# Spike counts added straight into a residual kept times five, in a two-layer cross-attention and feed-forward kernel

## The chip, the cores and the metric

The kernel runs on all eight cores of one Trainium2 chip. The metric is the device time of the slowest core, in microseconds (us), lower is better. A profile is one execution of the program, taken by the hardware profiler; unless said otherwise, rows are those of core 0, the slowest of that execution. PE is TensorE (PEld its weight loads), DVE is VectorE, ACT is ScalarE, POOL is GpSimd, SP is SyncE, and L767 is line 767 of the kernel.

## What is computed

`x` has 2 x 2048 rows of 512 numbers, and four layers are added to it one after the other, each on the normalised rows:

```python
x = x + cross_attention_16_heads(layernorm(x), ctx)          # layer 0, attention
x = x + spike_counts(square(relu(layernorm(x) @ W_fc.T)) @ W_proj.T) / 5
x = x + cross_attention_1_head(layernorm(x), ctx)            # softmax(q k) v, v with a bias bv
x = x + (layernorm(x) @ CB.T) * (SCB / 127) + bias
```

The second line is a spiking neuron run for five steps: `mem = 0.9 * mem + y - reset`, with a spike when `mem > 1`. As `y` is the same in every step, the number of spikes (0 to 5) depends on `y` alone and is the number of five thresholds that `y` exceeds. `layernorm` subtracts the mean and divides by the root of variance plus eps, with eps = 1e-5.

## The kernel before

Each core has 512 rows, as four tiles t of 128 rows (`x_rows[:, t]`, 128 x 512, float32, in SBUF), and all the weights. Matmuls of precision are made of three products of split operands: each float32 tile is cut into a rounded part (`_hi`, made by a cast on ACT) and a rest (`_lo`, made by a subtraction on DVE or POOL), and `split_matmul` (L91 to L93) multiplies hi by hi, lo by hi and hi by lo. Every engine has a queue of its own, worked off in order; the engines meet by semaphores only, and the order of each queue is written out by hand.

Stages: layer 0's attention (to about 90 us of the span; within it, for layer 1, the keys and the values, `values1`, L666 to L670, where the bias row `bv_rows` is added to a product in PSUM); normalisation "b" (to 97 us); the hidden stage (97 to 164 us), where for each of 16 hidden tiles f PE makes `psum_fc` (psum_o and psum_q in turn), ACT applies relu (L538), DVE squares (L748, `sq_done`), ACT makes `h_hi` (L544) and DVE `h_lo` (L607), while POOL makes the weights' rests (L343) and PE projects the tiles already done into `psum_rows`, one bank for each t. `hidden(f)` on PE (L1005) waits for `sq_done` of tile f - 2, as the two share a bank. In the loop on DVE (L746 to L752) the tiles 1 to 7 of f are also given a small step on other data (`query_bias_step`).

Then comes the tail, whose order stands in four lists: `TAIL_PE`, `TAIL_ACT`, `TAIL_DVE`, `TAIL_POOL` (L60 to L79). There the last eight hidden tiles are projected for t = 0 to 3, and each tile goes through `neurons` (the spikes, L754 to L773), `stats_c`, `rstd_c` (POOL), `apply_c`, `turn_c` (transposes on PE, hi on ACT, lo on DVE), `scores`, `softmax`, `turn_p`, `values`, `middle` (adds layer 1's attention to `x_rows`, L801), the same normalisation "d", `linear` and `finish` (adds the last product, L813) and the store. `neurons` is three parts in the list of DVE, with parts of other tiles between them. Each part holds up to two steps n, and each step is two instructions, one for each half of the columns:

```python
n == 0:   count  = (y > threshold[0])                  # TENSOR_SCALAR, L764
n 1 to 4: count  = (y > threshold[n]) + count          # SCALAR_TENSOR_TENSOR, L767
n == 5:   x_rows = count * (1 / 5) + x_rows            # SCALAR_TENSOR_TENSOR, L771
```

So a tile takes twelve instructions: two, eight and two. A step waits for the one before on the same half (`spikes[half]`); the two halves lie between each other, so that this wait ends in time. Also touched: `inverse_std` on POOL (L345), which adds eps; `linear_weights` on POOL (L409), which divides the scales by 127 (L412), multiplies the last four weight tiles (L416), which ACT then casts (L447) and POOL subtracts (L343); `add_bias` on POOL (L421, L426), which adds the bias row to `x_rows` after normalisation "d".

Of the kernel before, what the change touches and what calls it, by code (L numbers as in the profile page):

```python
# [136 lines left out]
def cross_attention_ffn_twice(nc, ctx, dram, out):  # L137
    def sb(name, shape, dt=F32, stack=ctx):
        return stack.enter_context(nc.sbuf_tensor(name, shape, dt))
# [49 lines left out]
    cb_hi, cb_lo = pair("cb", [P, KT, D])  # L189
    count = sb("count", [P, 2, D])  # L190
    probs1 = sb("probs1", [P, 2, CTX])
# [41 lines left out]
    h_hi_done, h_lo_done, proj_done, y_filled = sem("h_hi_done"), sem("h_lo_done"), sem("proj_done"), sem("y_filled")  # L233
    spikes, x2_ready = [sem("spikes0"), sem("spikes1")], sem("x2_ready")

    turn_filled, turn_hi_done, turn_lo_done = (
# [101 lines left out]
    def _(pool):  # L338
# [6 lines left out]
        def inverse_std(n, t):  # L345
            i = norm_index[n]
            pool.wait_ge(mean_var_done[n], t + 1)
            nc.gpsimd.tensor_scalar(var_eps[:, i, t:t + 1], mean_var[:, i, t, 1:2], EPS, None,  # L348
                                    ALU.add).then_inc(var_eps_done[n], 1)
            pool.wait_ge(var_eps_done[n], t + 1)  # L350
            nc.gpsimd.tensor_tensor(rstd[:, i, t:t + 1], var_eps[:, i, t:t + 1], minus_half[:],
                                    ALU.pow).then_inc(rstd_done[n], 1)
# [56 lines left out]
        def linear_weights(_):  # L409

            pool.wait_ge(rows_loaded["scb"], 16)
            nc.gpsimd.tensor_scalar(scb_rows[:], scb_rows[:], 1.0 / 127.0, None, ALU.mult).then_inc(scb_divided, 1)  # L412
            pool.wait_ge(scb_divided, 1)
            for j in range(len(WEIGHTS) - KT, len(WEIGHTS)):
                pool.wait_ge(raw_loaded[j % RAW_RING], 16 * (j // RAW_RING + 1))
                nc.gpsimd.tensor_tensor(raw[:, j % RAW_RING], raw[:, j % RAW_RING], scb_rows[:], ALU.mult  # L416
                                        ).then_inc(cb_scaled, 1)
            for j in range(len(WEIGHTS) - KT, len(WEIGHTS)):
                weight_lo(j)

        def add_bias(t):  # L421

            pool.wait_ge(xn_ready["d"], t + 1)
            if t == 0:
                pool.wait_ge(rows_loaded["bias"], 16)
            nc.gpsimd.tensor_tensor(x_rows[:, t], x_rows[:, t], bias_rows[:], ALU.add).then_inc(biased, 1)  # L426
# [151 lines left out]
    def _(dve):  # L578
# [87 lines left out]
        def values1(j):  # L666
            dve.wait_ge(v1_filled, j + 1)
            if j == 0:
                dve.wait_ge(rows_loaded["bv1"], 16)
            nc.vector.tensor_tensor(v1_rows[:, j], psum_q[0:HK], bv_rows[0:HK], ALU.add).then_inc(v1_biased, 1)  # L670

# [58 lines left out]
        def query_bias_step(e):  # L730
# [12 lines left out]
            else:  # L743
                nc.vector.tensor_tensor(bqk_lo[:], bqk[:], bqk_hi[:].bitcast(F32), ALU.subtract).then_inc(bqk_step, 1)

        for f in range(NF):  # L746
            dve.wait_ge(relu_done, f + 1)
# [3 lines left out]
            if 1 <= f <= KT + 2:  # L751
                query_bias_step(f - 1)  # L752

        def neurons(t, part):  # L754

            for n in range(2 * part, 2 * part + 2):
                for half in range(2):
                    cols = slice(half * D // 2, (half + 1) * D // 2)
                    c, y, before = count[:, t % 2, cols], psum_rows[:, t, cols], LIF_STEPS * t
                    if n == 0:  # L760
                        dve.wait_ge(y_filled, t + 1)
                        if t >= 2:
                            dve.wait_ge(x2_ready, 2 * (t - 1))
                        nc.vector.tensor_scalar(c, y, thresholds[0], None, ALU.is_gt).then_inc(spikes[half], 1)  # L764
                    elif n < LIF_STEPS:
                        dve.wait_ge(spikes[half], before + n)
                        nc.vector.scalar_tensor_tensor(out=c, in0=y, scalar=thresholds[n], in1=c,  # L767
                                                       op0=ALU.is_gt, op1=ALU.add).then_inc(spikes[half], 1)
                    else:
                        dve.wait_ge(spikes[half], before + LIF_STEPS)  # L770
                        nc.vector.scalar_tensor_tensor(out=x_rows[:, t, cols], in0=c, scalar=1.0 / LIF_STEPS,  # L771
                                                       in1=x_rows[:, t, cols], op0=ALU.mult, op1=ALU.add
                                                       ).then_inc(x2_ready, 1)  # L773

# [34 lines left out]
        def finish(t):  # L809
            dve.wait_ge(biased, t + 1)  # L810
            for i, cols in enumerate(out_parts(t)):
                dve.wait_ge(f_filled, t + i + 1)
                nc.vector.tensor_tensor(x_rows[:, t, cols], out_bank(t, i), x_rows[:, t, cols], ALU.add  # L813
                                        ).then_inc(out_ready[t], 1)

# [322 lines left out]
```

## Time and profile before

| | us |
|---|---|
| median of 3 runs (lowest, highest) | 228.41 (228.05, 228.5) |
| the profiled execution's own time | 229.56 |
| its span, slowest core (core 0) | 228.0 |
| spans of the eight cores | 224.6 to 228.0 |
| mean granted TensorE clock of the eight cores | 0.954 to 0.970 |
| PE busy, of the span of core 0 | 202.8 (89%) |
| DVE busy | 138.6 (61%) |
| POOL busy | 112.1 (49%) |
| ACT busy | 90.7 (40%) |

The span runs from the first to the last instruction; the execution's own time is 1.56 us longer. A granted clock of 1.00 is 2.4 GHz, 0.50 is 1.2 GHz. In a timeline an instruction's busy time overlaps that of its follower a little, so steps are best read from start to start; "x2" is two instructions in one row. What stands in brackets is how long the engine was idle before the row, and whose end it then followed.

### The profile page before, as it was taken

The page shows a single profiled execution, that of the slowest core. Times are in us where ns is not written, and L with a number is a line of the kernel's source. Part 1 is how long each engine was busy: PE and PEld are TensorE (multiplying, and loading weights), DVE is VectorE, ACT ScalarE, POOL GpSimd, SP SyncE. Part 2 cuts the span into 40 slices and gives each one's busy share as a digit, 9 for nine tenths or more (in the row PEclk, how much of TensorE's full clock was granted, in tenths as well). Part 3 has the DMA queues.
Part 4 walks back from the last instruction along what each step waited for, and adds up shares of the span by engine and source line. Part 5 has one row for each costly group of instructions (what it writes and reads, how often), then busy time and mean ns, then how long its engine had stood idle before and what let it go on. Part 6 is the DMA issues. An engine that isn't in the chain of part 4 may idle for free.

```text
span 228.0 us, 3734 instructions; the slowest of 8 cores (224.6 to 228.0 us)
## 1 busy us (share of the span) xinstructions
PE 202.8 (89%) x1012; PEld 161.2 (71%) x1012; DVE 138.6 (61%) x266; ACT 90.7 (40%) x250; POOL 112.1 (49%) x132
## 2 busy tenths in 40 slices
PE   0099999697999998899999999999999997699975
PEld 0095768366765847798888888888888885697765
DVE  6467477749693419927655542235549889746762
ACT  0086588657554010456755544454440112202210
POOL 5454158935446303379877764459773001203350
PEclk9999999889999999999999999999999999855999
DMA  5998001203700300015565455520000000000013
GB/s 109 266 342 232 1 1 50 92 0 111 304 4 3 92 0 0 0 49 166 164 179 142 138 139 133 150 90 0 0 3 0 0 1 3 0 1 0 0 48 139
DMA packets 9236, 17.97 MB, mean 79 GB/s; under 512 B 1280, under 2 KB 1664, under 8 KB 9088
## 3 DMA queue, kind: packets, MB, share of 16 engines
q1 hardware_dynamic: 9216, 17.73, 27.0%
q8 instruction: 9, 0.15, 0.3%
q14 instruction: 11, 0.09, 0.1%
HBM read 16.68 MB, written 1.05 MB: 78 GB/s over the span
## 4 chain that ended last, share of the span: by engine, by line
PE 70%; DVE 13%; issue 8%; DMA 3%; ACT 3%; POOL 1%; SPq 1%; DVEq 0%; ACTq 0%; POOLq 0%
PE psum_rows L91 11%; PE psum_rows L93 11%; PE psum_rows L92 11%; PE psum_q L93 5%; PE psum_q L92 5%; PE psum_q L91 5%; PE psum_o L91 3%; PE psum_o L93 3%; PE psum_o L92 3%; DMA x_rows<-x 3%; PE psum_o L913 2%; PE psum_o L916 2%; PE psum_tr L1055 2%; DVE minus_max L645 2%; DVE stats L581 2%
## 5 line engine op out<-in xcount | busy, mean ns | idle before, releaser
L492 ACT ACTIVATE exps<-psum_rows,bias_max 128x154 f32<-128x154 f32 x64 | 24.1, 390 | 15.5 <-DVE bias_max L648 14.6
L348 POOL TENSOR_SCALAR var_eps<-mean_var 128x1 f32<-128x1 f32 x16 | 3.5, 218 | 54.0 <-DVE mean_var L586 54.0
L386 POOL TENSOR_TENSOR probs<-exps,inv_sum 128x512 f32<-128x512 f32 x16 | 16.7, 1041 | 23.5 <-DVE inv_sum L683 21.9
L343 POOL TENSOR_TENSOR fc_lo<-raw,fc_hi 128x512 fp32r<-128x512 f32 x16 | 22.0, 1383 | 9.6 <-ACT fc_hi L447 9.6
L91 PE MATMUL psum_rows<-pr_hi,h_hi 128*128 128x512 f32 x64 | 25.4, 396 | 0.0
L93 PE MATMUL psum_rows<-pr_hi,h_lo 128*128 128x512 f32 x64 | 25.0, 391 | 0.0
L92 PE MATMUL psum_rows<-pr_lo,h_hi 128*128 128x512 f32 x64 | 24.9, 389 | 0.0
L343 POOL TENSOR_TENSOR pr_lo<-raw,pr_hi 128x512 fp32r<-128x512 f32 x16 | 21.6, 1356 | 6.5 <-ACT pr_hi L447 6.5
L607 DVE TENSOR_TENSOR h_lo<-hidden_rows,h_hi 128x512 fp32r<-128x512 f32 x16 | 14.9, 934 | 13.4 <-ACT h_hi L544 13.4
L645 DVE TENSOR_REDUCE minus_max<-psum_rows 128x4 f32<-128x616 f32 x16 | 12.8, 798 | 10.2 <-PE psum_rows L93 10.2
L655 DVE COPY pt<-psum_tr 128x512 f32<-128x512 f32 (+1 forms) x20 | 13.0, 685 | 5.1 <-PE psum_tr L903 5.0
L555 ACT CAST xt_hi<-psum_tr 128x512 fp32r<-128x512 f32 x8 | 4.7, 587 | 28.0 <-PE psum_tr L1055 28.0
L835 PE MATMUL psum_tr<-ident,xn 128*128 128x128 f32 x24 | 4.4, 326 | 12.5 <-DVE xn L594 12.5
L91 PE MATMUL psum_rows<-k_hi,q_hi 128*128 128x308 f32 x32 | 11.5, 360 | 4.3 <-DVE q_lo L607 4.0
L93 PEld LDWEIGHTS psum_rows<-pr_hi,h_lo 128*128 128x128 f32 x64 | 12.0, 188 | 2.8
L748 DVE SCALAR_TENSOR_TENSOR hidden_rows<-psum_o,hidden_rows 128x512 f32<-128x512 f32 x8 | 5.5, 690 | 13.9 <-ACT hidden_rows L538 13.9
L544 ACT CAST h_hi<-hidden_rows 128x512 fp32r<-128x512 f32 x16 | 9.9, 621 | 9.9 <-DVE hidden_rows L748 9.9
L92 PEld LDWEIGHTS psum_rows<-pr_lo,h_hi 128*128 128x128 f32 x64 | 12.0, 188 | 2.6
L91 PE MATMUL psum_o<-xt_hi,fc_hi 128*128 128x512 f32 (+1 forms) x36 | 13.5, 374 | 0.4 <-DVE hidden_rows L748 0.4
L91 PEld LDWEIGHTS psum_rows<-pr_hi,h_hi 128*128 128x128 f32 x64 | 12.0, 188 | 2.5
L91 PE MATMUL psum_q<-xt_hi,fc_hi 128*128 128x512 f32 (+1 forms) x36 | 13.3, 370 | 0.0
L93 PE MATMUL psum_q<-xt_hi,fc_lo 128*128 128x512 f32 (+1 forms) x36 | 13.3, 370 | 0.0
(160 smaller groups left out, 560.5 us busy)
## 6 DMA issues: line engine op xcount, KB each, us to landing
raw<-weights SPq DMA_DIRECT2D x44, 256.0 KB, 2.8
x_rows<-x SPq DMA_DIRECT2D x4, 256.0 KB, 4.2
wk_sb<-wk SPq DMA_DIRECT2D x2, 512.0 KB, 7.1
wv_sb<-wv SPq DMA_DIRECT2D x2, 512.0 KB, 8.0
wq_sb<-wq SPq DMA_DIRECT2D x1, 1024.0 KB, 10.3
out<-x_rows SPq DMA_DIRECT2D x3, 256.0 KB, 3.4
bv_rows<-bv SPq DMA_DIRECT2D x1, 256.0 KB, 10.0
scb_rows<-scb SPq DMA_DIRECT2D x1, 256.0 KB, 5.3
```

Source lines behind the costliest of these rows:

```text
L91: nc.tensor.matmul(out, stat[0], mov[0], start=start, stop=False)
L92: nc.tensor.matmul(out, stat[0], mov[1], start=False, stop=False)
L93: return nc.tensor.matmul(out, stat[1], mov[0], start=False, stop=stop)
L343: nc.gpsimd.tensor_tensor(lo, raw[:, j % RAW_RING], hi.bitcast(F32), ALU.subtract).then_inc(w_lo_done, 1)
L386: nc.gpsimd.tensor_tensor(first, tile[:, :, 0:P], scale.to_broadcast([P, GH, P]), ALU.mult)
L492: ins = nc.scalar.activation(exps[:, s % 2, h * CTX:(h + 1) * CTX], score_slot(s)[:, h // 2, (h % 2) * CTX:(h % 2 + 1) * CTX], ACT.Exp, bi ...
L544: nc.scalar.copy(h_hi[:, f % HELD], hidden_rows[:, f % 3]).then_inc(h_hi_done, 1)
L555: nc.scalar.copy(to, view(psum_turn[n])).then_inc(turn_hi_done[n], 1)
L607: nc.vector.tensor_tensor(to, source, hi.bitcast(F32), ALU.subtract).then_inc(done, 1)
L645: nc.vector.tensor_reduce(minus_max[:, s], score_slot(s).rearrange("p a (h c) -> p a h c", h=2), AX_X, ALU.max, negate=True).then_inc(max_ ...
L655: nc.vector.tensor_copy(pt[0:SIZE[b], (NB * g + b) % PT_RING], bank(turn)[0:SIZE[b]]).then_inc(tr_done, 1)
L748: nc.vector.scalar_tensor_tensor(out=hidden_rows[:, f % 3], in0=psum_fc[f % 2][:], scalar=0.0, in1=hidden_rows[:, f % 3], op0=ALU.max, op1 ...
```

## The change

A residual of five times x is kept from the spikes on. Within the loop of the hidden tiles, DVE multiplies `x_rows[:, t]` by five (tiles f = 7 to 10, for t = 0 to 3). Each spike step then adds its comparison to `x_rows` itself, ten instructions for a tile, and the buffer `count` and the step with 1/5 are gone. A row of five times x has five times the mean and 25 times the variance, so eps of the normalisations "c" and "d" is multiplied by 25; layer 1's values and their bias are multiplied by five on DVE, the last bias by five on POOL, and `finish` multiplies by 1/5.

```diff
--- before.py
+++ after.py
@@ -187,7 +187,6 @@
     h_hi, h_lo = pair("h", [P, HELD, ROWS])
     hidden_rows = sb("hidden_rows", [P, 3, ROWS])
     cb_hi, cb_lo = pair("cb", [P, KT, D])
-    count = sb("count", [P, 2, D])
     probs1 = sb("probs1", [P, 2, CTX])
     pt1_hi, pt1_lo = pair("pt1", [HK, 2, 2, P])
     xd = sb("xd", [P, 2, D])
@@ -232,6 +231,7 @@
     fc_filled, relu_done, sq_done = sem("fc_filled"), sem("relu_done"), sem("sq_done")
     h_hi_done, h_lo_done, proj_done, y_filled = sem("h_hi_done"), sem("h_lo_done"), sem("proj_done"), sem("y_filled")
     spikes, x2_ready = [sem("spikes0"), sem("spikes1")], sem("x2_ready")
+    x1_scaled, bv_scaled, bias_scaled = sem("x1_scaled"), sem("bv_scaled"), sem("bias_scaled")
 
     turn_filled, turn_hi_done, turn_lo_done = (
         {n: sem(f"turn_{what}_{n}") for n in "cpd"} for what in ("filled", "hi_done", "lo_done"))
@@ -344,8 +344,9 @@
 
         def inverse_std(n, t):
             i = norm_index[n]
+            eps = EPS * (LIF_STEPS ** 2 if n in "cd" else 1)
             pool.wait_ge(mean_var_done[n], t + 1)
-            nc.gpsimd.tensor_scalar(var_eps[:, i, t:t + 1], mean_var[:, i, t, 1:2], EPS, None,
+            nc.gpsimd.tensor_scalar(var_eps[:, i, t:t + 1], mean_var[:, i, t, 1:2], eps, None,
                                     ALU.add).then_inc(var_eps_done[n], 1)
             pool.wait_ge(var_eps_done[n], t + 1)
             nc.gpsimd.tensor_tensor(rstd[:, i, t:t + 1], var_eps[:, i, t:t + 1], minus_half[:],
@@ -410,6 +411,8 @@
 
             pool.wait_ge(rows_loaded["scb"], 16)
             nc.gpsimd.tensor_scalar(scb_rows[:], scb_rows[:], 1.0 / 127.0, None, ALU.mult).then_inc(scb_divided, 1)
+            pool.wait_ge(rows_loaded["bias"], 16)
+            nc.gpsimd.tensor_scalar(bias_rows[:], bias_rows[:], float(LIF_STEPS), None, ALU.mult).then_inc(bias_scaled, 1)
             pool.wait_ge(scb_divided, 1)
             for j in range(len(WEIGHTS) - KT, len(WEIGHTS)):
                 pool.wait_ge(raw_loaded[j % RAW_RING], 16 * (j // RAW_RING + 1))
@@ -422,7 +425,7 @@
 
             pool.wait_ge(xn_ready["d"], t + 1)
             if t == 0:
-                pool.wait_ge(rows_loaded["bias"], 16)
+                pool.wait_ge(bias_scaled, 1)
             nc.gpsimd.tensor_tensor(x_rows[:, t], x_rows[:, t], bias_rows[:], ALU.add).then_inc(biased, 1)
 
         parts = {"weights": linear_weights, "rstd_c": lambda t: inverse_std("c", t),
@@ -664,10 +667,13 @@
                                         ALU.add).then_inc(k1_done, 1)
 
         def values1(j):
-            dve.wait_ge(v1_filled, j + 1)
             if j == 0:
                 dve.wait_ge(rows_loaded["bv1"], 16)
-            nc.vector.tensor_tensor(v1_rows[:, j], psum_q[0:HK], bv_rows[0:HK], ALU.add).then_inc(v1_biased, 1)
+                nc.vector.tensor_scalar(bv_rows[0:HK], bv_rows[0:HK], float(LIF_STEPS), None, ALU.mult).then_inc(bv_scaled, 1)
+                dve.wait_ge(bv_scaled, 1)
+            dve.wait_ge(v1_filled, j + 1)
+            nc.vector.scalar_tensor_tensor(out=v1_rows[:, j], in0=psum_q[0:HK], scalar=float(LIF_STEPS), in1=bv_rows[0:HK],
+                                           op0=ALU.mult, op1=ALU.add).then_inc(v1_biased, 1)
 
         def folded_lo(r):
             part = slice(2 * r, 2 * r + 2)
@@ -743,6 +749,10 @@
             else:
                 nc.vector.tensor_tensor(bqk_lo[:], bqk[:], bqk_hi[:].bitcast(F32), ALU.subtract).then_inc(bqk_step, 1)
 
+        def residual_times_steps(t):
+
+            nc.vector.tensor_scalar(x_rows[:, t], x_rows[:, t], float(LIF_STEPS), None, ALU.mult).then_inc(x1_scaled, 1)
+
         for f in range(NF):
             dve.wait_ge(relu_done, f + 1)
             nc.vector.scalar_tensor_tensor(out=hidden_rows[:, f % 3], in0=psum_fc[f % 2][:], scalar=0.0,
@@ -750,27 +760,22 @@
             product_lo(h_hi_done, f + 1, h_lo[:, f % HELD], hidden_rows[:, f % 3], h_hi[:, f % HELD], h_lo_done)
             if 1 <= f <= KT + 2:
                 query_bias_step(f - 1)
+            if KT + 3 <= f < KT + 3 + T:
+                residual_times_steps(f - KT - 3)
 
         def neurons(t, part):
 
-            for n in range(2 * part, 2 * part + 2):
+            for n in range(2 * part, min(2 * part + 2, LIF_STEPS)):
                 for half in range(2):
                     cols = slice(half * D // 2, (half + 1) * D // 2)
-                    c, y, before = count[:, t % 2, cols], psum_rows[:, t, cols], LIF_STEPS * t
                     if n == 0:
                         dve.wait_ge(y_filled, t + 1)
-                        if t >= 2:
-                            dve.wait_ge(x2_ready, 2 * (t - 1))
-                        nc.vector.tensor_scalar(c, y, thresholds[0], None, ALU.is_gt).then_inc(spikes[half], 1)
-                    elif n < LIF_STEPS:
-                        dve.wait_ge(spikes[half], before + n)
-                        nc.vector.scalar_tensor_tensor(out=c, in0=y, scalar=thresholds[n], in1=c,
-                                                       op0=ALU.is_gt, op1=ALU.add).then_inc(spikes[half], 1)
+                        dve.wait_ge(x1_scaled, t + 1)
                     else:
-                        dve.wait_ge(spikes[half], before + LIF_STEPS)
-                        nc.vector.scalar_tensor_tensor(out=x_rows[:, t, cols], in0=c, scalar=1.0 / LIF_STEPS,
-                                                       in1=x_rows[:, t, cols], op0=ALU.mult, op1=ALU.add
-                                                       ).then_inc(x2_ready, 1)
+                        dve.wait_ge(spikes[half], (LIF_STEPS - 1) * t + n)
+                    nc.vector.scalar_tensor_tensor(out=x_rows[:, t, cols], in0=psum_rows[:, t, cols], scalar=thresholds[n],
+                                                   in1=x_rows[:, t, cols], op0=ALU.is_gt, op1=ALU.add
+                                                   ).then_inc(spikes[half] if n < LIF_STEPS - 1 else x2_ready, 1)
 
         def stats_c(t):
             dve.wait_ge(x2_ready, 2 * (t + 1))
@@ -810,8 +815,8 @@
             dve.wait_ge(biased, t + 1)
             for i, cols in enumerate(out_parts(t)):
                 dve.wait_ge(f_filled, t + i + 1)
-                nc.vector.tensor_tensor(x_rows[:, t, cols], out_bank(t, i), x_rows[:, t, cols], ALU.add
-                                        ).then_inc(out_ready[t], 1)
+                nc.vector.scalar_tensor_tensor(out=x_rows[:, t, cols], in0=x_rows[:, t, cols], scalar=1.0 / LIF_STEPS,
+                                               in1=out_bank(t, i), op0=ALU.mult, op1=ALU.add).then_inc(out_ready[t], 1)
 
         parts = {"neurons": neurons, "stats_c": stats_c, "apply_c": lambda t: norm_apply("c", t),
                  "turn_c": lambda t: turn_rows("c", t), "softmax": softmax, "turn_p": turn_p, "middle": middle,
```

## Rows read from the trace of the kernel before

**Rows 1.** Windows, core 0: busy of PE, PEld, DVE, ACT, POOL; clock, DMA.

```profile
97.00:169.40 72.40, 72.04 (x333) 59.12 (x332) 34.36 (x39) 37.86 (x67) 52.46 (x39) 1.00 0.39 106
169.40:187.20 17.80, 17.80 (x91) 15.00 (x90) 15.69 (x44) 1.65 (x4) 4.07 (x6) 1.00 0.00 0
187.20:197.50 10.30, 6.95 (x47) 5.70 (x46) 9.93 (x28) 1.80 (x5) 1.56 (x4) 1.00 0.01 2
197.50:211.10 13.60, 13.59 (x45) 11.60 (x46) 7.27 (x17) 2.77 (x8) 3.11 (x7) 0.50 0.00 1
```

**Rows 2.** Timeline of VectorE, tile 3: start, us [idle before, releaser].

```profile
187.25 0.69 DVE L782 TENSOR_TENSOR xt_lo<-psum_tr,xt_hi 128x512 fp32r<-128x512 f32 x1 [0.86 <-ACT xt_hi L555]
...
193.21 0.75 DVE L771 SCALAR_TENSOR_TENSOR x_rows<-count,x_rows 128x256 f32<-128x256 f32 x2
193.88 0.68 DVE L782 TENSOR_TENSOR xt_lo<-psum_tr,xt_hi 128x512 fp32r<-128x512 f32 x1
...
196.71 0.55 DVE L594 TENSOR_SCALAR xn<-x_rows,mean_var,rstd 128x512 f32<-128x512 f32 x1
```

**Rows 3.** Groups of VectorE instructions by form, from 97 us on.

```profile
L767 DVE SCALAR_TENSOR_TENSOR count<-psum_rows,count 128x256 f32<-128x256 f32 x32 | 11.3, 411 | 0.0
...
L764 DVE TENSOR_SCALAR count<-psum_rows 128x256 f32<-128x256 f32 x8 | 3.0, 419 | 2.8 <-PE psum_rows L93 2.8
...
L771 DVE SCALAR_TENSOR_TENSOR x_rows<-count,x_rows 128x256 f32<-128x256 f32 x8 | 3.0, 412 | 0.0
```

**Rows 4.** Timelines of GpSimd, ScalarE and VectorE: last weights, then tile 0.

```profile
157.96 5.96 POOL L416 TENSOR_TENSOR raw<-raw,scb_rows 128x512 f32<-128x512 f32 x4 [0.21 <-POOL scb_rows L412]
...
166.07 2.18 ACT L447 CAST cb_hi<-raw 128x512 fp32r<-128x512 f32 x4
...
180.07 0.69 DVE L782 TENSOR_TENSOR xt_lo<-psum_tr,xt_hi 128x512 fp32r<-128x512 f32 x1 [0.66 <-ACT xt_hi L555]
```

**Rows 5.** Timeline of TensorE, the two waits that VectorE ends late.

```profile
194.81 0.31 PE L91 MATMUL psum_q<-m_hi,xt_hi 128*128 128x154 f32 x1 [0.94 <-DVE xt_lo L782]
...
197.51 1.09 PE L1055 MATMUL psum_tr<-ident,xn 128*128 128x128 f32 x4 [0.93 <-DVE xn L594]
```

**Rows 6.** Timelines of VectorE and GpSimd in the tail, side by side.

```profile
217.49 1.34 DVE L594 TENSOR_SCALAR xd<-x_rows,mean_var,rstd 128x512 f32<-128x512 f32 x1 [0.65 <-POOL rstd L351]
...
217.28 1.27 POOL L426 TENSOR_TENSOR x_rows<-x_rows,bias_rows 128x512 f32<-128x512 f32 x1
```

**Rows 7.** Timelines around hidden tiles 10 and 11: VectorE, GpSimd, TensorE.

```profile
150.71 0.69 DVE L748 SCALAR_TENSOR_TENSOR hidden_rows<-psum_o,hidden_rows 128x512 f32<-128x512 f32 x1 [3.17 <-ACT hidden_rows L538]
152.27 1.15 DVE L607 TENSOR_TENSOR h_lo<-hidden_rows,h_hi 128x512 fp32r<-128x512 f32 x1 [0.87 <-ACT h_hi L544]
153.51 0.69 DVE L748 SCALAR_TENSOR_TENSOR hidden_rows<-psum_q,hidden_rows 128x512 f32<-128x512 f32 x1
155.07 1.31 DVE L607 TENSOR_TENSOR h_lo<-hidden_rows,h_hi 128x512 fp32r<-128x512 f32 x1 [0.87 <-ACT h_hi L544]
...
151.56 4.26 POOL L343 TENSOR_TENSOR fc_lo<-raw,fc_hi 128x512 fp32r<-128x512 f32 x3 [2.35 <-ACT fc_hi L447]
...
155.30 0.39 PE L91 MATMUL psum_q<-xt_hi,fc_hi 128*128 128x512 f32 x1
```

**Rows 8.** Timeline of TensorE and VectorE at hidden tile 2, where TensorE did wait.

```profile
101.41 0.69 DVE L748 SCALAR_TENSOR_TENSOR hidden_rows<-psum_o,hidden_rows 128x512 f32<-128x512 f32 x1 [3.62 <-ACT hidden_rows L538]
102.35 0.47 PE L91 MATMUL psum_o<-xt_hi,fc_hi 128*128 128x512 f32 x1 [0.36 <-DVE hidden_rows L748]
```

**Rows 9.** Timelines of VectorE, GpSimd and TensorE where the values of layer 1 start.

```profile
69.06 0.69 DVE L670 TENSOR_TENSOR v_rows<-psum_q,bv_rows 77x512 f32<-77x512 f32 x1
...
69.27 1.04 POOL L386 TENSOR_TENSOR probs<-exps,inv_sum 128x512 f32<-128x512 f32 x1 [0.55 <-DVE inv_sum L683]
...
70.88 0.63 PE L903 MATMUL psum_tr<-ident,probs 128*128 128x128 f32 x4 [0.18 <-issue]
```

**Rows 10.** Window of core 2, its low clock (columns as above).

```profile
191.80:208.90 17.10, 16.36 (x59) 14.27 (x60) 11.04 (x26) 3.03 (x9) 3.58 (x7) 0.50 0.01 1
```

## The prediction, made before the changed kernel was run

> **What bounds the kernel now.** I read the windows by stage first, then the timelines of PE and DVE next to each other, and last the spans and clocks of the cores. From 97 to 187 us PE is busy all the time (72.04 of 72.40 us and 17.80 of 17.80) at a granted clock of 1.00, with DVE busy 34.36 and 15.69 us beside it: only what delays PE counts there. Between 187.2 and 197.5 us it is the other way round: DVE is busy 9.93 of 10.30 us and PE 6.95. From 197.5 to 211.1 us PE is full again (13.59 of 13.60), but at a clock of 0.50, its lower level of 1.2 GHz [rows 1]. So the change touches a DVE that sets the pace for some 10 us and is covered elsewhere, and the clock falls just behind those 10 us.
>
> **The spikes.** Ten instructions replace twelve for each tile. Per instruction nothing gets dearer by the rows: comparison and add into `count` takes 411 ns, the lone comparison 419, the last add into `x_rows` 412 [rows 3]; the new form has the operands of the first (one in PSUM, one in SBUF). Start to start the dropped pair costs 193.88 - 193.21 = 0.67 us [rows 2]. Four tiles would give 2.7 us, but a tile's gain counts only where DVE itself is late:
> - Tiles 0 to 2: the shortened last part is followed in DVE's queue by something that waits for others. Tile 0 is followed, after its statistics, by the comparison of tile 1, which waits for PE (all 2.8 us of idle time of that group are waits for `psum_rows`) [rows 3]. Tile 1 is followed by `turn_c` of tile 0, which already waits 0.66 us for ACT's `xt_hi` [rows 4]; tile 2 by `turn_c` of tile 1, which waits 0.86 us for the same [rows 2]. These idle times grow by 0.67 us each. Gain 0; it would be more only if PE, full at that time, were earlier.
> - Tile 3: no idle time stands between 187.25 us and `xn` at 196.71 [rows 2]. The pair at 193.21 goes, so `turn_c` of tile 2, the statistics, GpSimd's root and `xn` of tile 3 all come 0.67 us sooner. PE waits for just these two: 0.94 us for `xt_lo`, and until 197.51 us (0.93 us) for `xn` [rows 5]. The first wait shrinks to 0.27, the second keeps its length but ends 0.67 us sooner, and PE, full afterwards, passes this on to the end. **Gain 0.67 us.** Late next is PE itself.
>
> **The residual times five.** Four TENSOR_SCALAR of 128x512, SBUF to SBUF, in the hidden stage. Alone such a one takes 0.55 us [rows 2]; beside an add of GpSimd, which began 0.21 us sooner, it took 1.34 and ended 0.28 us behind it [rows 6]. So DVE and GpSimd exclude each other here.
> - Tiles f = 7 to 9: each is queued behind `h_lo`, where DVE then idles about as long as it did before the square at 150.71 (3.17 us) [rows 7]. Cover enough for even 1.34 us, cost 0; without that cover it would be what follows.
> - Tile f = 10 has no cover. `h_lo` ends at 153.42, the square of tile 11 starts at 153.51, and GpSimd has three subtractions in a row, 151.56 to 155.82 [rows 7]. `h_lo` took 1.15 instead of the 0.69 of other tiles, so it slipped in between the first and the second. The multiplication then waits for the second, whose end I put a third of 4.26 us ahead of the last: 155.82 - 1.3 = 154.5. It would end 0.28 us later, the square of tile 11 starts near 154.75 and ends at 155.4. PE goes on 0.25 us behind such an end (101.41 + 0.69 = 102.10 to 102.35 [rows 8]), so at 155.7, against 155.30 now [rows 7]: 0.4 us. Then ACT and DVE run late with tile 12. GpSimd's steps are rough; if the multiplication meets a free moment (0.55 us) the square ends at 154.7 and PE loses nothing. If the next `h_lo` also waits behind GpSimd, as the one at 155.07 did for 1.31 us [rows 7], tiles 14 and 15 lose as much again. Bounds 0 and 1.2 us. **I take 0.3 us**, near the single collision.
>
> **The values of layer 1.** One TENSOR_SCALAR of 77x512 comes ahead of the add at 69.06 us, at most 0.55 us by the row above [rows 2, 9]; the add becomes a SCALAR_TENSOR_TENSOR of the same operands. DVE's own lateness is covered, since `v_hi` is only wanted later. But GpSimd's normalisation of the last weights starts at 69.27 [rows 9] and would meet the new instruction. Its result is what PE transposes at 70.88, with 0.18 us of idle time just before, and PE is full after that. Bounds: 0 (GpSimd is first) and 0.3 us (GpSimd held until 69.6). **I take 0.15 us**, the middle.
> The Trainium skill, page "SBUF — State Buffer", section "Who interferes with whom", says that the one that comes second is blocked fully until the first has finished. By that rule this term would be the upper end, 0.3 us, and the whole sum 0.15 us worse.
>
> **The rest.** Scaling the bias is one more instruction on GpSimd ahead of the four multiplications that end at 157.96 + 5.96 = 163.92 us; such an instruction takes 1.3 to 1.5 us, and ACT starts the casts at 166.07, all four ready by then [rows 4]. Cost 0, with 0.7 us to spare; past that, one cast waits while the product that needs it comes over 40 us later. `finish` keeps its size and its operands (PSUM and SBUF) and only turns into the form of `hidden_rows`, 0.69 us for 512 columns [rows 8]: 0, give or take 0.02 us. Eps is a constant: 0. No DMA and no queue of SP changes.
>
> **The sum.** -0.67 + 0.30 + 0.15 = -0.22 us: the profiled execution of 229.56 us would take 229.34, and the median of the runs, 228.41, which is 1.15 us shorter for the same program, becomes 228.2. What a measurement of this kernel can tell from no change is about 0.2%, 0.46 us.
>
> **The rivals.**
> 1. *The collisions cost nothing or next to it* (below 0.2 us together), and the 0.67 us arrive: 227.7 to 227.9. For it speaks that GpSimd's times are rough and that the three earlier multiplications are covered; against it that `h_lo` next to the critical one is stretched twice [rows 7]. Chance 0.20.
> 2. *The clock.* It fell at 197.5 us, behind a stretch in which PE was busy 6.95 of 10.30 us [rows 1]. One of its waits there now shrinks by 0.67 us, so the fall may come later or the recovery sooner. Low stretches here are of two lengths, 13.6 us on core 0 [rows 1] and 17.1 on core 2 [rows 10]. At half clock a difference of 3.5 us is worth 1.7 of time: 228.2 - 1.7 = 226.5 where the slowest core gains one, and up to 1.7 more than forecast where it loses one, 229.9. If the clock did not fall at all, the 13.6 us would be bounded by DVE's 7.27 busy us and its waits; halfway is 3.2 us, 225.0. Against it: the windows of every core show the fall in this place, and PE will still wait for DVE there. Chance 0.14 for a gain, 0.02 for a loss.
> 3. *The hidden stage takes more than the tail gives*: slower. Place: the square of tile 11 at 153.51 us and its followers. The point from which it decides is where PE has lost 0.67 - 0.15 + 0.46 = 0.98 us there; at the upper bound of 1.2 the sum is +0.7, that is 229.1. For it: GpSimd goes on without a break with its multiplications to 163.92 [rows 4], now one instruction more, so each `h_lo` may collide; against it: from tile 13 on DVE has spare time. Chance 0.18.
> 4. *The change does less than it says*: the pair is gone from the queue, but something else holds `turn_c` of tile 2. Before, DVE came to it at 193.88 without idle time, so ACT's cast was ready by then [rows 2]; whether it is ready 0.67 us sooner no row of mine shows. In the extreme the gain is 0 and the costs stay: 228.4 + 0.45 = 228.9. Chance 0.02, counted with slower.
>
> **How the numbers follow.** The forecast (within 0.46 us of before, with its own range of 227.95 to 228.87) has 0.44. Faster: 0.20 + 0.14 = 0.34. Slower: 0.18 (rival 3) + 0.02 (a loss by the clock) + 0.02 (rival 4) = 0.22. The range leaves out the far half of the clock rival and the worst of the slower ones: 226.9 to 229.1, which takes in rivals 1 and most of 3.
>
> **What would show it.** In the profile after: ten comparisons for each tile, near 0.41 us; longer waits of DVE for ACT behind tiles 1 and 2 (1.3 and 1.5 us); PE's wait for `xt_lo` of tile 2 down to 0.3 us. In the hidden stage four multiplications, three near 0.55 us with no wait of PE behind them, and the fourth over 1 us with PE idle 0.3 to 0.4 us before hidden tile 13. Near 69 us GpSimd some 0.2 us later. The forecast is wrong if PE has no wait near 155 us (then faster), if it has several (then slower), or if the low clock on the slowest core has another length than 13.6 us.

## The result and the profile after

The changed kernel takes 228.07 us (median of 20 runs, 227.69 to 229.19), the kernel before 228.64 (20 runs, 228.05 to 229.34). The ratio is 0.9977, with a 95% interval of 0.9969 to 0.9986: 0.57 us faster, just clear of what can be measured. In a part of the executions of the experiments some cores had a granted clock of 0.81 up to about 180 us of the span, whatever the kernel, which adds some 14 us; times below are of undisturbed executions only (no core with a mean clock under 0.95), and where a kernel had none (e4, e7, e8, e11) its profile is read on undisturbed cores or by order of events.

The page of the slowest core after (core 2, own time of the execution 227.77 us):

```profile
span 226.0 us, 3730 instructions; the slowest of 8 cores (220.6 to 226.0 us)
...
PE 202.9 (90%) x1012; PEld 161.0 (71%) x1012; DVE 138.4 (61%) x263; ACT 90.5 (40%) x250; POOL 113.2 (50%) x133
```

And its group of comparisons, of all tiles in one (busy us, mean ns, idle us before and whose end ended it):

```profile
L776 DVE SCALAR_TENSOR_TENSOR x_rows<-psum_rows,x_rows 128x256 f32<-128x256 f32 x40 | 14.0, 412 | 3.5 <-PE psum_rows L93 3.5
```

40 comparisons, 10 for each tile, at 412 ns, as the first group of [rows 3] had it with 411: nothing got dearer, eight are fewer. By the 0.67 us of a pair that takes 2.7 us out of VectorE's queue; the kernel got a fifth of it. To compare executions whose cores start differently, I count from the square of hidden tile 10 (`hidden_rows`, 150.71 us on core 0 before [rows 7], 149.15 on core 2 after). The hidden stage on core 2 after, VectorE, GpSimd, TensorE:

```profile
149.15 0.69 DVE L758 SCALAR_TENSOR_TENSOR hidden_rows<-psum_o,hidden_rows 128x512 f32<-128x512 f32 x1 [2.83 <-ACT hidden_rows L541]
150.71 1.13 DVE L610 TENSOR_TENSOR h_lo<-hidden_rows,h_hi 128x512 fp32r<-128x512 f32 x1 [0.87 <-ACT h_hi L547]
151.76 1.52 DVE L754 TENSOR_SCALAR x_rows<-x_rows 128x512 f32<-128x512 f32 x1
153.20 0.68 DVE L758 SCALAR_TENSOR_TENSOR hidden_rows<-psum_q,hidden_rows 128x512 f32<-128x512 f32 x1
```

```profile
149.98 4.43 POOL L343 TENSOR_TENSOR fc_lo<-raw,fc_hi 128x512 fp32r<-128x512 f32 x3 [2.33 <-ACT fc_hi L450]
...
155.97 1.51 POOL L415 TENSOR_SCALAR bias_rows<-bias_rows 128x512 f32<-128x512 f32 x1
```

```profile
154.13 0.47 PE L91 MATMUL psum_q<-xt_hi,fc_hi 128*128 128x512 f32 x1 [0.24 <-DVE hidden_rows L758]
```

The multiplication of the last residual (L754, 151.76) is 1.52 us long. The one for tile 9, at 145.90 on the same core, took 0.41. GpSimd's third subtraction starts at 152.9, so the second ended there, and the multiplication ends at 151.76 + 1.52 = 153.28, just behind it. After that the square of tile 11 comes 4.05 us after the square of tile 10 instead of 2.80 [rows 7], and TensorE waits for it: the first matmul of hidden tile 13 starts 4.98 us after the square of tile 10 instead of 155.30 - 150.71 = 4.59, and the next follows it 0.08 us more slowly. From here on TensorE is 0.45 us late (its transposes of tile 0 in the tail stand at 28.43 instead of 27.99).

The tail on core 2, VectorE (answering to [rows 2, 4]) and TensorE's waits (to [rows 5]):

```profile
178.96 0.69 DVE L787 TENSOR_TENSOR xt_lo<-psum_tr,xt_hi 128x512 fp32r<-128x512 f32 x1 [1.26 <-ACT xt_hi L558]
...
183.87 0.74 DVE L776 SCALAR_TENSOR_TENSOR x_rows<-psum_rows,x_rows 128x256 f32<-128x256 f32 x2
185.79 0.69 DVE L787 TENSOR_TENSOR xt_lo<-psum_tr,xt_hi 128x512 fp32r<-128x512 f32 x1 [1.18 <-ACT xt_hi L558]
...
191.08 0.74 DVE L776 SCALAR_TENSOR_TENSOR x_rows<-psum_rows,x_rows 128x256 f32<-128x256 f32 x2
191.75 0.68 DVE L787 TENSOR_TENSOR xt_lo<-psum_tr,xt_hi 128x512 fp32r<-128x512 f32 x1
...
194.57 0.55 DVE L597 TENSOR_SCALAR xn<-x_rows,mean_var,rstd 128x512 f32<-128x512 f32 x1
```

```profile
189.48 0.63 PE L1060 MATMUL psum_tr<-ident,xn 128*128 128x128 f32 x4 [0.66 <-DVE xn L597]
...
192.68 0.31 PE L91 MATMUL psum_q<-m_hi,xt_hi 128*128 128x154 f32 x1 [0.27 <-DVE xt_lo L787]
...
195.37 0.86 PE L1060 MATMUL psum_tr<-ident,xn 128*128 128x128 f32 x4 [0.94 <-DVE xn L597]
```

The waits for ACT behind the shortened tiles 1 and 2 grew to 1.26 and 1.18 us, and TensorE's wait for `xt_lo` of tile 2 fell from 0.94 to 0.27. The transposes of tile 3 start at 195.37 - 149.15 = 46.22, against 197.51 - 150.71 = 46.80 before [rows 5, 7]: 0.58 us sooner, which is what the runs show. But -0.67 from tile 3 and +0.45 from the hidden stage would only make -0.22. Something gave 0.35 more. It stands in the row at 185.79: `turn_c` of tile 1 starts 36.64 after the square of hidden tile 10, and was at 187.25 - 150.71 = 36.54 before [rows 2], only 0.10 later, though the cast it waits for came 0.45 later. That cast of ACT, on core 0 before and on core 2 after:

```profile
186.21 0.59 ACT L555 CAST xt_hi<-psum_tr 128x512 fp32r<-128x512 f32 x1 [0.57 <-PE psum_tr L1055]
```

```profile
185.10 0.59 ACT L558 CAST xt_hi<-psum_tr 128x512 fp32r<-128x512 f32 x1 [0.57 <-PE psum_tr L1060]
```

Before, VectorE began at 187.25, 0.45 us behind the end of the cast (186.80), on all eight cores; after, at 185.79, 0.10 behind it (185.69). TensorE shows the same difference at the transposes of tile 2, which wait for VectorE's `xn`: 0.66 us after (189.48 above), and before

```profile
190.94 0.63 PE L1055 MATMUL psum_tr<-ident,xn 128*128 128x128 f32 x4 [0.99 <-DVE xn L594]
```

So VectorE ended three of TensorE's waits late before, and not just the two of [rows 5].

The values, near 69 us before and here at 67 (core 2; VectorE, GpSimd, TensorE), against [rows 9]:

```profile
67.45 0.42 DVE L672 TENSOR_SCALAR bv_rows<-bv_rows 77x512 f32<-77x512 f32 x1
```

```profile
67.73 1.04 POOL L387 TENSOR_TENSOR probs<-exps,inv_sum 128x512 f32<-128x512 f32 x1 [0.55 <-DVE inv_sum L689]
```

```profile
69.35 0.63 PE L908 MATMUL psum_tr<-ident,probs 128*128 128x128 f32 x4 [0.19 <-issue]
```

GpSimd's normalisation starts 0.28 us after the new instruction and has the 1.04 us it had before; TensorE's idle time ahead of its transposes is 0.19 instead of 0.18, and from them to the square of hidden tile 10 it is 149.15 - 69.35 = 79.80 us, against 150.71 - 70.88 = 79.83 before.

The view of the cores, though, holds the largest effect (span, mean granted clock):

```profile
core 0: 222.6 us, clock 0.992
core 1: 220.6 us, clock 1.000
core 2: 226.0 us, clock 0.962
core 3: 225.8 us, clock 0.962
core 4: 222.1 us, clock 0.992
core 5: 225.8 us, clock 0.955
core 6: 224.0 us, clock 0.970
core 7: 226.0 us, clock 0.962
```

Cores 0, 1 and 4 are 3.4 to 5.4 us shorter than the slowest. Their clock did not fall in the tail. Windows of core 2, then of core 0 over the same 13.70 us of its own span (columns as in group 1):

```profile
186.40:195.40 9.00, 6.64 (x46) 5.46 (x45) 8.68 (x26) 1.80 (x5) 1.56 (x4) 1.00 0.01 3
195.40:209.10 13.70, 13.70 (x46) 11.67 (x47) 7.23 (x17) 2.77 (x8) 3.47 (x7) 0.51 0.00 1
```

```profile
195.40:209.10 13.70, 11.31 (x63) 8.79 (x62) 10.91 (x24) 3.36 (x9) 5.08 (x9) 1.00 0.00 1
```

In these 13.70 us core 0's TensorE does 63 matmuls at a clock of 1.00, with 11.31 us busy, where core 2's does 46 and is busy throughout; VectorE, busy 10.91 us, is then what TensorE waits for. In the kernel before no core did this (means of 0.954 to 0.970); after, 49 of 160 (20 executions of eight cores) have a mean of 0.985 or more. It did not reach the time, as the kernel takes what its slowest core takes, and in each of the 20 executions that one had a clock of 0.955 or 0.962.

### The profile page after: what moved, and what is told of

Read it like the earlier page. It is cut to its first block, busy times and chain, and to the rows that moved or that the text cites. A ratio compares the mean times of both kernels' runs of the same rounds, so it can differ in the third digit from the quotient of the medians.

```text
span 226.0 us, 3730 instructions; the slowest of 8 cores (220.6 to 226.0 us)
## 1 busy us (share of the span) xinstructions
PE 202.9 (90%) x1012; PEld 161.0 (71%) x1012; DVE 138.4 (61%) x263; ACT 90.5 (40%) x250; POOL 113.2 (50%) x133
## 4 chain that ended last, share of the span: by engine, by line
PE 70%; DVE 12%; issue 7%; DMA 4%; ACT 3%; POOL 1%; SPq 1%; DVEq 0%; ACTq 0%; POOLq 0%
PE psum_rows L91 12%; PE psum_rows L92 11%; PE psum_rows L93 11%; PE psum_q L91 5%; PE psum_q L93 5%; PE psum_q L92 5%; DMA raw<-weights 4%; PE psum_o L91 3%; PE psum_o L93 3%; PE psum_o L92 3%; PE psum_o L918 2%; PE psum_o L921 2%; DVE minus_max L648 2%; DVE stats L584 2%; PE psum_tr L1060 2%
## 5 line engine op out<-in xcount | busy, mean ns | idle before, releaser
L776 DVE SCALAR_TENSOR_TENSOR x_rows<-psum_rows,x_rows 128x256 f32<-128x256 f32 x40 | 14.0, 412 | 3.5 <-PE psum_rows L93 3.5
```

Source lines behind the costliest of these rows:

```text
L776: nc.vector.scalar_tensor_tensor(out=x_rows[:, t, cols], in0=psum_rows[:, t, cols], scalar=thresholds[n], in1=x_rows[:, t, cols], op0=ALU. ...
```

## The experiments

**The multiplication at hidden tile 10.** The changed kernel with that multiplication issued elsewhere:

```diff
-            if KT + 3 <= f < KT + 3 + T:
-                residual_times_steps(f - KT - 3)
+            for t in {KT + 3: (0,), KT + 4: (1, 2), KT + 5: (3,)}.get(f, ()):
+                residual_times_steps(t)
```

> The changed kernel with the four multiplications of the residual issued at hidden tiles 7, 8, 8 and 9 instead of 7, 8, 9 and 10. Theory (the one at tile 10 collides with GpSimd and costs TensorE 0.45 us): TensorE's wait of 0.24 us before hidden tile 13 is gone, everything behind it comes 0.45 us sooner than in the changed kernel, about 227.6 us, 1.0 us below before. Rival (the wait is a step whose time the tail takes back, since VectorE paces the stretch behind it): the wait goes, but the last tile's transposes come at the same time as in the changed kernel, 228.1 us. If the multiplications in pairs collide at tile 8 instead, TensorE waits there and nothing is gained.

Core 1, VectorE and then TensorE:

```profile
148.65 0.69 DVE L758 SCALAR_TENSOR_TENSOR hidden_rows<-psum_o,hidden_rows 128x512 f32<-128x512 f32 x1 [2.84 <-ACT hidden_rows L541]
150.21 1.15 DVE L610 TENSOR_TENSOR h_lo<-hidden_rows,h_hi 128x512 fp32r<-128x512 f32 x1 [0.86 <-ACT h_hi L547]
151.45 0.69 DVE L758 SCALAR_TENSOR_TENSOR hidden_rows<-psum_q,hidden_rows 128x512 f32<-128x512 f32 x1
```

```profile
194.42 1.09 PE L1060 MATMUL psum_tr<-ident,xn 128*128 128x128 f32 x4 [0.93 <-DVE xn L597]
```

Between `h_lo` and the square of tile 11 there is nothing now, the square comes 2.80 after that of tile 10, no wait of TensorE follows, and the transposes of tile 3 stand at 45.77 instead of 46.22: 0.45 us, as the theory had it. The two multiplications at tile 8 collided with nothing that counts. Undisturbed times: 227.20 and 227.46 us. The same kernel was measured twice more:

> The kernel with the multiplications at tiles 7, 8, 8 and 9 again, next to the changed kernel on one chip. Theory: 0.45 us below the changed kernel, 1.0 us below before (the profile put the last tile's transposes 0.44 us sooner). Rival: the same as the changed kernel within 0.1 us.

> The kernel with the multiplications at tiles 7, 8, 8 and 9, without extra matmuls, a third time. Theory: 1.0 us below before, ratio 0.9955, since the profile put the last tile's transposes 1.0 us sooner than before. Rival: ratio 0.9977, that of the changed kernel.

e8 gave no undisturbed time; e12 gave 226.51 and 227.00, and the same 45.76 to 45.78 on five of its six undisturbed cores. The four times (median 227.1) lie 1.0 us below the changed kernel's median and 1.5 below before. The profile accounts for 0.45 and 1.0 of these; with four runs the rest is left open. One thing my theory did not foresee: of the undisturbed cores of e1, e8 and e12, 72 of 122 kept the clock in the tail, against 64 of 213 in the changed kernel (e7 below included), though TensorE's four waits there are as long. With fewer fallen cores the slowest of them may come out sooner; that this is the rest was not shown.

**The pair of tile 3, and the pair of tile 2, alone.** The kernel before with the fifth comparison left out for one tile (`LEAN`, 3 or 2), so that its spikes are counted wrong there, and its counts of waits adapted (not shown in this part of the edit):

```diff
+                    if t == LEAN and n == LIF_STEPS - 1:
+                        continue
```

> The kernel before, with the fifth threshold's comparison left out for tile 3 alone, so that VectorE issues one pair less (ten instead of twelve instructions) in that tile and nowhere else. Theory: this pair is on the path, the last tile's transposes for the third layer come 0.67 us sooner after the square of hidden tile 10 and the time falls by 0.67 us, to about 228.0. Rival (the gain of the change came from tile 2): below 0.2 us.

VectorE and TensorE on core 1:

```profile
149.62 0.69 DVE L749 SCALAR_TENSOR_TENSOR hidden_rows<-psum_o,hidden_rows 128x512 f32<-128x512 f32 x1 [3.17 <-ACT hidden_rows L539]
```

```profile
195.75 0.67 PE L1058 MATMUL psum_tr<-ident,xn 128*128 128x128 f32 x4 [0.93 <-DVE xn L595]
```

195.75 - 149.62 = 46.13 instead of 46.80: 0.67 us, and three undisturbed runs of 228.01, 228.20 and 228.76 us. The lateness of 0.45 us at `turn_c` of tile 1 was still there. On three of the eight cores of this profile the clock did not fall (20 of 50 undisturbed cores in all executions), so this pair is enough for that.

> The kernel before, with the fifth threshold's comparison left out for tile 2 alone. By my prediction the pair of tile 2 lies in front of a wait for ScalarE and gives nothing: 228.6. By the profile of the changed kernel VectorE began the split behind it 0.10 instead of 0.45 us after ScalarE's end, so the rival is 0.35 us, 228.3: the lateness belongs to the pair of tile 2.

VectorE and TensorE on core 4 (square of hidden tile 10 at 149.41):

```profile
185.60 0.69 DVE L785 TENSOR_TENSOR xt_lo<-psum_tr,xt_hi 128x512 fp32r<-128x512 f32 x1 [1.17 <-ACT xt_hi L556]
186.21 0.68 DVE L582 BATCH_NORM_STATS2 stats<-x_rows 128x6 f32<-128x512 f32 x1
187.34 0.18 DVE L587 BATCH_NORM_AGGREGATE mean_var<-stats 128x2 f32<-128x6 f32 x1 [0.46 <-DVE stats L582]
```

```profile
196.21 1.09 PE L1058 MATMUL psum_tr<-ident,xn 128*128 128x128 f32 x4 [0.93 <-DVE xn L595]
```

This was a surprise in two steps. `turn_c` of tile 1 (185.60) does start 0.10 us behind the cast, as after the change. But now the aggregation of the statistics (187.34) starts 0.46 us after them, where this took 0.11 us in the kernel before, and with it everything is where it was: 196.21 - 149.41 = 46.80. The ratio is 1.0002 (0.9955 to 1.0048), an interval too wide to tell 0.35 us from none; the rows tell it. So the pair of tile 2 is worth nothing, as I had said, and the lateness of 0.35 us is still there, but two instructions of VectorE further on.

**The lateness.** The kernel before with two tiny instructions more:

```diff
             if 1 <= f <= KT + 2:
                 query_bias_step(f - 1)
+            if f in (8, 9):
+                nc.vector.memset(spare[:], 0.0)
```

> The kernel before with two tiny VectorE instructions (fills of 128x1) added at hidden tiles 8 and 9, where VectorE idles. If the 0.45 us between ScalarE's end and VectorE's start at the split of tile 1 come from where in its stream of instructions VectorE then is (a fetch of instructions), the two extra ones move it: the lateness is gone from this place or stands at another. If it comes from the last add of tile 2 just before it, it stays 0.45 us, and the time is unchanged within 0.1 us either way unless the lateness moves off the path.

VectorE and TensorE on core 4 (square of tile 10 at 149.45):

```profile
184.39 0.96 DVE L774 SCALAR_TENSOR_TENSOR x_rows<-count,x_rows 128x256 f32<-128x256 f32 x2
185.64 0.69 DVE L785 TENSOR_TENSOR xt_lo<-psum_tr,xt_hi 128x512 fp32r<-128x512 f32 x1 [0.29 <-ACT xt_hi L556]
```

```profile
195.90 1.03 PE L1058 MATMUL psum_tr<-ident,xn 128*128 128x128 f32 x4 [0.94 <-DVE xn L595]
```

It went the other way: the second of the last two adds of tile 2 now starts late (the pair takes 0.96 us, where it had 0.75), in front of a wait for ACT that hides it. The transposes of tile 3 stand at 195.90 - 149.45 = 46.45, 0.35 us sooner, from two instructions *added*. So the lateness belongs to a place in VectorE's stream of instructions, not to an operation: with a pair less ahead of it (and the pair's waits, which no row shows) it moved two rows on, with two fills more it moved one row back. A fetch of instructions would do this. The DMA section of each of the three profiles shows one transfer of 0.01 MB here, up to 1 us behind the late row (at 187.9 us on core 0 before), on a queue that the profile calls `q14 instruction`. For which engine it is no row says, and that it is the cause was not shown. The change takes out and puts in instructions and waits ahead of that place, so it moves the lateness too; after it no row of this stretch shows any. On core 2 after such a transfer stands at 186.9 us, 1.1 behind the start of `turn_c` of tile 1, where VectorE had waited 1.18 us for ACT: a lateness inside this wait could not be seen. That it is there was not shown either.

**The clock.** Matmuls of old operands into a bank that nobody reads then, in front of what TensorE waits for (the lines changed in `TAIL_PE`, and the new part; the entry in the table of parts is left out here):

```diff
+        def warm(count):
+            for _ in range(count):
+                nc.tensor.matmul(psum_tr[:, 1], h_hi[:, 0, 0:P], pr_hi[:, 0], start=True, stop=True)
-           ("project", 3, 5, 8), ("turn_p", 0), ("scores", 1), ("turn_c", 2), ("values", 0), ("turn_p", 1),
-           ("scores", 2), ("turn_c", 3), ("values", 1), ("turn_p", 2), ("scores", 3), ("turn_d", 0), ("values", 2),
+           ("project", 3, 5, 8), ("turn_p", 0), ("scores", 1), ("warm", 2), ("turn_c", 2), ("values", 0), ("warm", 2), ("turn_p", 1),
+           ("warm", 1),           ("scores", 2), ("warm", 4), ("turn_c", 3), ("values", 1), ("turn_p", 2), ("scores", 3), ("turn_d", 0), ("values", 2),
```

> The spread kernel of the experiment before, with nine matmuls on old data put into TensorE's queue where it waits between the transposes of tile 2 and those of tile 3 (2, 2, 1 and 4 of them; 0.23 us each, into a PSUM bank nobody reads then). Theory (the clock falls on a core because TensorE waits in this stretch; cores on which it did not fall in the changed kernel end 3.6 to 5 us sooner): no core falls any more, every core's last transposes come about 63.0 us after the square of hidden tile 10 as on the cores that stayed at full clock, and the time falls by 3 to 4 us against the spread kernel, to about 224. Rival (the fall has nothing to do with these waits, for instance a limit on power): the clock falls on most cores as before and the matmuls cost up to 0.5 us.

> The kernel with nine extra matmuls again, for its time against before. By the profile of the first run all cores that were not slowed otherwise kept the full clock, and their last transposes came 5.4 us sooner than in the kernel before: 223.3 us, a ratio of 0.977. Rival: an effect that one execution showed by chance; ratio above 0.99.

Undisturbed times 223.31 and 224.08, then 223.66 and 223.71 us. TensorE on core 1 of the second (L1110 the extra matmuls, L1060 the transposes of tiles 1 to 3):

```profile
182.15 0.60 PE L1060 MATMUL psum_tr<-ident,xn 128*128 128x128 f32 x4
...
186.40 0.67 PE L1110 MATMUL psum_tr<-pr_hi,h_hi 128*128 128x512 f32 x2
187.22 0.63 PE L1060 MATMUL psum_tr<-ident,xn 128*128 128x128 f32 x4 [0.15 <-issue]
...
189.07 0.63 PE L1110 MATMUL psum_tr<-pr_hi,h_hi 128*128 128x512 f32 x2
...
190.05 0.48 PE L1110 MATMUL psum_tr<-pr_hi,h_hi 128*128 128x512 f32 x1
...
192.02 1.12 PE L1110 MATMUL psum_tr<-pr_hi,h_hi 128*128 128x512 f32 x4
193.11 0.63 PE L1060 MATMUL psum_tr<-ident,xn 128*128 128x128 f32 x4
```

The extra matmuls fill the waits and delay nothing: the transposes of tile 3 stand at 45.77 as without them. No core's clock fell there; all eight spans lie between 219.1 and 221.9 us, with mean clocks of 0.985 to 1.000.

> The kernel before with 14 such matmuls in the same places (4, 2, 4 and 4, as its waits are longer). Theory: the clock does not fall in the tail, and the kernel takes about 4 us less than before although the spikes are unchanged, some 225; the change's own share on top of that is then 0.5 to 1 us. Rival: no effect of the extra matmuls, 228.6.

> The kernel before with 14 extra matmuls again. Its last transposes came 4.4 us sooner than without them: about 224.4 us, a ratio of 0.981. The kernel of the run ahead should be 1.0 us faster than this one, which is what spikes and placement give when the clock stays at full.

The kernel before with 14 of them: 224.70, 225.01, 224.82 and 224.83 us, ratio 0.9814 (0.9772 to 0.9856). So the low clock costs the kernel before 3.8 us by the medians (228.64 - 224.8) and 4.3 against its own undisturbed times of that session (228.92 and 229.26), some seven times what the change gave. With the clock held, the spread kernel is 1.1 us faster than the kernel before (223.7 to 224.8), which is the 1.0 that the profile shows for them.

> The spread kernel with only the four extra matmuls ahead of the transposes of tile 3, the longest wait (0.93 us). Theory that the clock answers to all the waits of the stretch: filling the longest alone keeps most cores at full clock, but one or another still falls, so the slowest core ends near 227. Rival: the last wait decides alone; no core falls and the time equals that of the kernel with nine, 223.3.

My theory fell here: with the wait ahead of the transposes of tile 3 alone filled (four matmuls) no core fell, the granted clock being 1.00 from 190 to 220 us on all eight. Of all undisturbed cores of its executions 28 of 30 have a mean of 0.985 or more, two have 0.977 and a span of 223.5 us, where no core with nine had less than 0.985. The rival said that the last wait decides alone, and that is more than this shows: no run fills one of the others alone, and shortening the third wait did something too (20 of 50 cores in e2, with waits of 0.99, 0.48, 0.28 and 0.93 us), while shortening the first did not (none of 20 in e4, with 0.66, 0.49, 0.94 and 0.94). On the two undisturbed cores the transposes of the last tile for the fourth layer come 62.93 us after the square of tile 10, as with all nine, against 67.1 to 67.6 in the spread kernel where the clock fell. It gave no undisturbed time, so that its time equals that of the kernel with nine is not shown.

**The changed kernel beside them.**

> The changed kernel itself on the same chip, for comparison: 0.5 us below before by all theories, with the clock in the tail at full on about a third of the cores.

It gave no undisturbed time; of the six undisturbed cores of its profile two did not fall, of all in its executions 15 of 53.

## Why the prediction was right, and where not

The forecast was 228.2, 0.22 us less than before and within 0.46 us of it, at 0.44. Measured were 228.07 and 0.57 us less. That is inside the range, but as a change it is more than twice the forecast and past the 0.46 us, in what I had called faster (0.34). That the time itself came so near 228.2 is in part luck: the kernel before came out at 228.64 in 20 runs, where I had 228.41 from three. By its steps:

- **Tile 3, -0.67 us**: right, shown alone by e2 (46.13 instead of 46.80).
- **Tiles 0 to 2, nothing**: right for the pairs (the waits for ACT grew; e3 measured 0). The step failed in what it left out: the 0.86 us of idle time at `turn_c` of tile 1 [rows 2] I read as a wait for ACT to the end, while ACT's cast had ended 0.45 us before it. Of these, 0.35 were VectorE's own lateness at a place in its stream; the change moved it, -0.35 us. A look at ACT's row would have shown it, and so would TensorE's third wait for VectorE (0.99 us at 190.94), where I had written that it waits for just two; where the lateness would go could not be read from the trace of before. My own sign for it was the wait of VectorE behind tile 2, forecast at 1.5 us and measured at 1.18.
- **Multiplication at tile 10, +0.30 (0 to 1.2)**: right in mechanism, wait and tile, undersized; it was 0.45 (e1). My working for the single collision had given 0.4, with the square of tile 11 some 4.04 us behind that of tile 10, and measured were 4.05; what was too small was the 0.3 that I took in its place. The multiplication ended just behind GpSimd's second subtraction, and the next `h_lo` took 0.80 us instead of 1.31, so nothing cascaded. The Trainium skill, page "SBUF — State Buffer", section "Who interferes with whom", says that when GpSimd and a VectorE instruction in a mode that uses both of its port pairs meet, which TENSOR_SCALAR can enter, the one that comes second is blocked until the first has finished. The 1.52 us here against 0.41 for tile 9 agree.
- **Values, +0.15 (0 to 0.3)**: 0. The new instruction took 0.42 us and ended 0.14 us behind GpSimd's start, which left no trace in GpSimd's 1.04 us (its rows are rough), so what failed here is that the two meet at a cost. By the rule of the Trainium skill, page "SBUF — State Buffer", section "Who interferes with whom", the normalisation, coming second, is held until the first has finished. That would be 67.87 on core 2; the trace has it at 67.73 with its old length, and so does not agree here.
- **The rest, 0**: right. The added scaling on GpSimd took 1.51 us, and ACT's casts of the last weights start 15.82 us behind the square of tile 10 on core 2 (164.97), against 166.07 - 150.71 = 15.36 before: the 0.45 us by which all is late there, and no more.
- **The clock** (rival 2, 0.14 for a gain): the mechanism was real on a third of the cores and absent in the time, as the slowest of eight had always fallen. I had weighed it for one core; for a metric of the slowest, all eight have to escape.
- **Rival 1** (the collisions cost nothing, 227.7 to 227.9): near in size, but not what happened. The collision cost 0.45 us, and the lateness gave most of it back.

Sum by the measured terms: -0.67 + 0.45 - 0.35 = -0.57. The forecast had -0.22, with one term missing and two off by 0.15 in opposite directions, which cancelled by luck. The interval of the ratio, 0.3 to 0.7 us, would not tell these terms apart; the rows do.

## What to carry to other kernels

Before you count an idle time as cover, subtract the end of what it is said to wait for: what is left over belongs to the engine itself, and here it moved when instructions were added or taken away ahead of it. Put new VectorE instructions with both ends in SBUF where GpSimd is idle and the next VectorE instruction is not due; one of four in the wrong place took back two thirds of the gain. And where TensorE's clock falls behind a stretch of short waits, first try to fill the waits with spare matmuls: nine of them, and 14 in the kernel before, were worth more than all that was saved on the late engine. The best kernel here is the changed one with the multiplications spread and nine such matmuls, 223.7 us, 4.9 below the median of before (5.4 below its times in that session).

## What the runs showed of the hardware

- VectorE started one instruction 0.35 us late at the same place in its stream on all eight cores of the profile before. A pair of instructions less ahead (e3) moved the place two rows on, two more (e4) one row back, where the lateness was 0.2 us.
- One wait of TensorE shorter by 0.67 us, in a stretch of 9 to 10 us in which it waits four times, let 20 of 50 cores keep 2.4 GHz (e2) where none had; in the changed kernel, with the first wait 0.33 us shorter too, it was 49 of 160. Four matmuls in the last of the four waits kept it on all eight cores in the one execution profiled (e11), nine on all 68 undisturbed cores of e5 and e9. Once fallen, the clock stayed at 1.2 GHz for 13.7 us in which TensorE was busy 13.70 (core 2 after).
